# Mamba scan: B product kept in PSUM, C product moved to GpSimd, carries and resets rewritten

**Trace summary.** The page is one execution under the profiler, slowest core; times in us unless marked ns, Lnnn a source line. Parts: engine busy times, 40 slices in busy tenths (PEclk is TensorE's granted clock), DMA queues, the critical chain, the costliest instruction groups (busy, mean ns, idle before and its releaser), DMA issues.

```text
span 1671.8 us, 12912 instructions
## 1 busy us (share of the span) xinstructions
PE 1212.9 (73%) x3810; PEld 591.7 (35%) x3818; DVE 1173.4 (70%) x2595; ACT 606.2 (36%) x1086; POOL 395.3 (24%) x284
## 2 busy tenths in 40 slices
...
DMA packets 11269, 17.74 MB, mean 11 GB/s; under 512 B 1304, under 2 KB 7584, under 8 KB 10688
## 3 DMA queue, kind: packets, MB, share of 16 engines
...
## 4 chain that ended last, share of the span: by engine, by line
PE 31%; DVE 16%; ACT 4%; issue 2%; POOL 1%; POOLq 0%; DVEq 0%; ACTq 0%
PE bankE L1663 7%; PE bankE L1741 5%; PE bankE L1132 3%; DVE b_yt L1458 2%; PE bankS L1705 1%; DVE b_m L1417 1%; PE bankE L518 1%; PE bankS L1183 1%; DVE b_pT L1430 1%; DVE c_tw L1833 1%; PE bankE L544 1%; DVE b_pT L1240 1%; DVE b_xnS L1240 1%; PE bankS L1182 1%; PE bankS L1690 1%
## 5 line engine op out<-in xcount | busy, mean ns | idle before, releaser
L284 POOL TENSOR_TENSOR cv<-cv,hc 128x1024 f32<-128x1024 f32 x60 | 141.4, 2356 | 308.0 <-DVE hc L683 307.7
L676 DVE TENSOR_TENSOR_SCAN hs<-dA,carry,dbx 128x512 f32<-128x512 f32 x128 | 185.6, 1490 | 3.9 <-ACT dA L358 0.5
L1663 PE MATMUL bankE<-c_h,c_w 128*128 128x512 f32 x288 | 152.3, 611 | 9.5 <-DVE c_tw L1833 6.6
L1636 ACT ACTIVATE c_h<-bankE,C 128x512 f32<-128x512 f32 x144 | 98.8, 688 | 120.8 <-PE bankE L1741 120.5
L395 ACT ACTIVATE sg<-bankE,C 128x512 f32<-128x512 f32 x80 | 54.9, 687 | 176.7 <-PE bankE L518 176.7
L1833 DVE SCALAR_TENSOR_TENSOR c_tw<-bankE,C,wb_ready 128x512 f32<-128x512 f32 x32 | 24.0, 750 | 131.4 <-PE bankE L1663 131.4
L449 PE MATMUL bankS<-bc,sel 96*128 96x512 bf16 x64 | 31.0, 484 | 102.1 <-DVE hc L683 89.0
L1741 PE MATMUL bankE<-c_fH,c_w1H 128*128 128x512 f32 x144 | 101.4, 704 | 0.0
L358 ACT ACTIVATE dA<-dl,Aneg 128x512 f32<-128x512 f32 x128 | 81.1, 709 | 26.6 <-DVE hs L676 26.5
L488 PE MATMUL bankE<-h2T,wg 128*128 128x512 f32 x128 | 74.8, 668 | 18.8 <-ACT sg L380 18.8
L1532 POOL TENSOR_TENSOR c_acc<-c_acc,c_tw 128x512 f32<-128x512 f32 x32 | 40.7, 1271 | 191.0 <-DVE c_tw L1833 190.8
...
## 6 DMA issues: line engine op xcount, KB each, us to landing
...
```

The costliest lines, as they stand in the source:

```text
L284: pool.tensor_tensor(cv[:, :, :], cv[:, :, :], hc[:, k % 2, :, :], ALU.add).then_inc(s["y_acc"], 1)
L676: V.tensor_tensor_scan(hs[:, h, :], dA[:, (HV * k + h) % DA, :], dbx[:, h, :], carry[:, k, h:h + 1], ALU.mult, ALU.add).then_inc(s["scan_d ...
L1636: act.activation(h[:, n % 3, :], E[k % 2][:, :], ACT.Gelu_apprx_tanh, bias=col("b1_3", k)).then_inc(s["c_h"], 1)
L1663: pe.matmul(E[2][:, :], w2[:, k, :], h[:, n % 3, :], start=(f == 0), stop=(f == FB3 - 1)).then_inc(s["c_down"], 1)
```

**Old kernel.**

| | us |
|---|---|
| median of three runs | 1671.3 |
| the profiled execution | 1673.58 |
| its span | 1671.8 |
| PE busy | 1212.9 (73%) |
| VectorE (DVE) busy | 1173.4 (70%) |
| ScalarE (ACT) busy | 606.2 (36%) |
| GpSimd (POOL) busy | 395.3 (24%) |

**Task.**

```python
dt, Bm, Cm = jnp.split(xc @ W_xproj.T, [R, R + N], axis=-1)
delta = jax.nn.softplus(dt @ W_dt.T + b_dt)
A = -jnp.exp(A_log)
dA = jnp.exp(delta[..., None] * A)
dBx = delta[..., None] * Bm[:, :, None, :] * xc[..., None]

def step(h, t):
    dA_t, dBx_t, C_t = t
    h = dA_t * h + dBx_t
    return (h, jnp.einsum('ben,bn->be', h, C_t))
h0 = jnp.zeros((Bb, ED, N), x.dtype)
_, ys = jax.lax.scan(step, h0, (dA.transpose(1, 0, 2, 3), dBx.transpose(1, 0, 2, 3), Cm.transpose(1, 0, 2)))
y = ys.transpose(1, 0, 2) + D_skip * xc
y = y * jax.nn.silu(z)
return y @ W_out.T
```

**Modification.** The B product is written to PSUM banks 1 and 2 (bank 2 holds the B row that it reads) and scanned from there, the half in bank 2 first. The C row goes to bank 0, and ScalarE copies it to one of two SBUF buffers. GpSimd multiplies the states by it and adds the product to `cv`. The states have three buffers. The next B row is issued after the first scan of a step, not after the B product. Carries become a maximum of a column with itself, and resets at a batch end a memset, or nothing. The four S banks become one tensor. Some semaphores are merged, and ORDER is rearranged throughout (below only its first changed line).

```diff
-    aB3.0 aB4.0 aB2.0 aF1.1 aR1.0 aF5.1 aR3.0 aF6.1 aF2.1 aR4.0 aF0.1 aF7.1 aM0.0 aF3.1 aM1.0 aM2.0 aF8.1 aF4.1 aF9.1 aM3.0 aM4.0 aN0.1
+    aB3.0 aB4.0 aB2.0 aF1.1 aR1.0 aF5.1 aR3.0 aF6.1 aF2.1 aF0.1 aR4.0 aF7.1 aM0.0 aF3.1 aM1.0 aM2.0 aF8.1 aF4.1 aF9.1 aM3.0 aN0.1 aM4.0
...
+    LATER_FIRST = (1, 0)
...
-    dbx = sb("dbx", [P, HV, G])
-    hs = sb("hs", [P, HV, G])
-    hc = sb("hc", [P, 2, HV, G])
+    dbx = bank[:, 1:3, :]
+    HS = 3
+    hs = sb("hs", [P, HS, HV, G])
+    hc = sb("hc", [P, HV, G])
+    cb = sb("cb", [P, 2, G])
...
             elif p[0] == "o" and k > 0:
 
+                weigh_state(i, k, hc)
                 at_least(pool, s["hc_ready"], i, NS, k + 1)
-                if k > 1:
-                    at_least(pool, s["y_acc"], i, NS - 1, k - 1)
-                pool.tensor_tensor(cv[:, :, :], cv[:, :, :], hc[:, k % 2, :, :], ALU.add).then_inc(s["y_acc"], 1)
+                pool.tensor_tensor(cv[:, :, :], cv[:, :, :], hc[:, :, :], ALU.add).then_inc(s["y_acc"], 1)
+            elif p == "o0":
+                weigh_state(i, 0, cv)
...
+        def weigh_state(i, k, dst):
+            at_least(pool, s["scan_done"], i, HV * NS, HV * (k + 1))
+            at_least(pool, s["cb_ready"], i, NS, k + 1)
+            if k > 1:
+                at_least(pool, s["y_acc"], i, NS - 1, k - 1)
+            pool.tensor_tensor(dst[:, :, :], hs[:, k % HS, :, :], cb[:, k % 2, :].unsqueeze(1).to_broadcast([P, HV, G]), ALU.mult).then_inc(s["hc_ready"], 1)
...
+            elif p[0] == "N":
+                at_least(act, s["Cb_ready"], i, NS, k + 1)
+                at_least(act, s["hc_ready"], i, NS, k - 1)
+                act.activation(cb[:, k % 2, :], S[0][:, :], ACT.Copy).then_inc(s["cb_ready"], 1)
             elif p[0] == "A":
                 for t in range(8 * k, 8 * k + 8):
-                    n, h = divmod(t, HV)
+                    n, h = t // HV, LATER_FIRST[t % HV]
...
                 if k > 0:
-                    at_least(pe, s["hc_ready"], i, NS, k)
+                    at_least(pe, s["cb_ready"], i, NS, k)
                 else:
                     at_least(pe, s["delta_ready"], i, HV, HV)
-                pe.matmul(S[1][:, :], sel[:, NS + k, :], bc3[:, :], start=True, stop=True).then_inc(s["Cb_ready"], 1)
-            elif p[0] == "n" and k + 1 < NS:
-                at_least(pe, s["dbx_done"], i, NS, k + 1)
-                pe.matmul(S[0][:, :], sel[:, k + 1, :], bc3[:, :], start=True, stop=True).then_inc(s["Bb_ready"], 1)
+                pe.matmul(S[0][:, :], sel[:, NS + k, :], bc3[:, :], start=True, stop=True).then_inc(s["Cb_ready"], 1)
+            elif p[0] == "o" and k + 1 < NS:
+                at_least(pe, s["scan_done"], i, HV * NS, HV * k + 1)
+                pe.matmul(S[2][:, :], sel[:, k + 1, :], bc3[:, :], start=True, stop=True).then_inc(s["Bb_ready"], 1)
...
-                V.tensor_tensor(dbx[:, :, :], dx[:, :, :], S[0][:, :].unsqueeze(1).to_broadcast([P, HV, G]), ALU.mult).then_inc(s["dbx_done"], 1)
+                V.tensor_tensor(dbx[:, :, :], dx[:, :, :], S[2][:, :].unsqueeze(1).to_broadcast([P, HV, G]), ALU.mult).then_inc(s["dbx_done"], 1)
             elif p[0] == "n":
-                for h in range(HV):
-                    at_least(V, s["dA_ready"], i, HV * NS, HV * k + h + 1)
-                    if h == 0:
+                for q, h in enumerate(LATER_FIRST):
+                    at_least(V, s["dA_ready"], i, HV * NS, HV * k + q + 1)
+                    if q == 0:
                         at_least(V, s["dbx_done"], i, NS, k + 1)
-                    V.tensor_tensor_scan(hs[:, h, :], dA[:, (HV * k + h) % DA, :], dbx[:, h, :], carry[:, k, h:h + 1],
+                        at_least(V, s["hc_ready"], i, NS, max(0, k + 1 - HS))
+                    V.tensor_tensor_scan(hs[:, k % HS, h, :], dA[:, (HV * k + q) % DA, :], dbx[:, h, :], carry[:, k, h:h + 1],
                                          ALU.mult, ALU.add).then_inc(s["scan_done"], 1)
             elif p[0] == "o":
                 at_least(V, s["scan_done"], i, HV * NS, HV * (k + 1))
-                at_least(V, s["Cb_ready"], i, NS, k + 1)
-                if k > 2:
-                    at_least(V, s["y_acc"], i, NS - 1, k - 2)
-                V.tensor_tensor(cv[:, :, :] if k == 0 else hc[:, k % 2, :, :], hs[:, :, :],
-                                S[1][:, :].unsqueeze(1).to_broadcast([P, HV, G]), ALU.mult).then_inc(s["hc_ready"], 1)
-                inc(V.tensor_copy(carry[:, k, :], hs[:, :, G - 1]))
+                if not ends_batch(i):
+                    inc(V.tensor_tensor(carry[:, k, :], hs[:, k % HS, :, G - 1], hs[:, k % HS, :, G - 1], ALU.max))
             elif p == "B1":
-                wait()
-                inc(V.tensor_scalar(carry[:, :, :], carry[:, :, :], col_at("keep", i), None, ALU.mult))
+                if ends_batch(i):
+                    wait()
+                    inc(V.memset(carry[:, :, :], 0.0))
```

More of the change, by code:

```diff
@@ L43 @@
                   ("w", 1), ("u", 1), ("rot_a", 3), ("rot_b", 3), ("odd", 1), ("scale", 1), ("bias", 1),
-                  ("b1_3", (E3N + 1) * FB3), ("b2_3", E3N + 1), ("rb1", E1N), ("rb3", E3N), ("keep", NG), ("fresh", NG)):
+                  ("b1_3", (E3N + 1) * FB3), ("b2_3", E3N + 1), ("rb1", E1N), ("rb3", E3N)):
     COLS[_name] = (_at, _n)
@@ L47, with ends_batch @@
 NCOL = _at
+def ends_batch(g):
+    return g % GPB == GPB - 1
 class Chain:
@@ L85 @@
 TABLES = 33056
-MAMBA_END = 125920
+MAMBA_END = 130016
 KL_END = 124416
@@ L98 @@
[L98 to L137, removed]
@@ L138 @@
-    cO0.3 cO1.3 cO2.3
+    aB3.0 aB4.0 aB2.0 aF1.1 aR1.0 aF5.1 aR3.0 aF6.1 aF2.1 aF0.1 aR4.0 aF7.1 aM0.0 aF3.1 aM1.0 aM2.0 aF8.1 aF4.1 aF9.1 aM3.0 aN0.1 aM4.0
+    aA0.1 an0.1 ao0.1 aN1.1 an1.1 aM5.0 ao1.1 aN2.1 aM6.0 an2.1 aM7.0 ao2.1 aN3.1 aM8.0 aA1.1 an3.1 ao3.1 aN4.1 an4.1 aM9.0 ao4.1 aN5.1
+    aM10.0 aM11.0 an5.1 aM12.0 ao5.1 aN6.1 aM13.0 an6.1 aM14.0 aM15.0 aA2.1 ao6.1 aN7.1 aL1.0 an7.1 aL3.0 aL4.0 ao7.1 aN8.1 aL5.0 an8.1
+    aR2.0 ao8.1 aR5.0 aA3.1 aN9.1 aR6.0 an9.1 aU0.0 ao9.1 aN10.1 aU1.0 an10.1 aU2.0 ao10.1 aN11.1 aU3.0 aU4.0 aU5.0 an11.1 aU6.0 ao11.1
@@ new lines @@
+    aN12.1 aU7.0 aU8.0 an12.1 aU9.0 ao12.1 aN13.1 aU10.0 an13.1 aU11.0 ao13.1 aN14.1 aU12.0 aU13.0 an14.1 aU14.0 ao14.1 aN15.1 aU15.0 an15.1
+    aU16.0 aU17.0 aU18.0 aU19.0 aL2.0 ao15.1 aB1.1 aL6.0 aB3.1 aB4.1 aL7.0 aB2.1 aF1.2 aR1.1 aF5.2 aR3.1 aF6.2 aF2.2 aR4.1 aF0.2 aF7.2 aM0.1
+    aF3.2 aM1.1 aM2.1 aF8.2 aF4.2 aF9.2 aM3.1 aN0.2 aM4.1 aA0.2 an0.2 ao0.2 aN1.2 an1.2 aM5.1 ao1.2 aN2.2 aM6.1 an2.2 aM7.1 ao2.2 aN3.2
+    aM8.1 aA1.2 an3.2 ao3.2 aN4.2 an4.2 aM9.1 ao4.2 aN5.2 aM10.1 an5.2 aM11.1 ao5.2 aM12.1 aN6.2 an6.2 aM13.1 aM14.1 aM15.1 aA2.2 ao6.2
@@ new lines @@
+    aN7.2 aL1.1 an7.2 aL3.1 aL4.1 ao7.2 aN8.2 aL5.1 an8.2 aR2.1 ao8.2 aR5.1 aA3.2 aN9.2 aR6.1 an9.2 aU0.1 ao9.2 aN10.2 aU1.1 an10.2 aU2.1
+    ao10.2 aN11.2 aU3.1 an11.2 aU4.1 ao11.2 aN12.2 aU5.1 an12.2 aU6.1 ao12.2 aN13.2 aU7.1 an13.2 aU8.1 ao13.2 aN14.2 aU9.1 an14.2 aU10.1
+    ao14.2 aN15.2 aU11.1 an15.2 aU12.1 ao15.2 aU13.1 aU14.1 aB1.2 aU15.1 aB3.2 aU16.1 aB4.2 aU17.1 aU18.1 aU19.1 aL2.1 aB2.2 aF1.3 aF5.3
+    aL6.1 aF6.3 aL7.1 aR1.2 aR3.2 aF2.3 aF0.3 aR4.2 aF7.3 aM0.2 aF3.3 aM1.2 aM2.2 aF8.3 aF4.3 aF9.3 aM3.2 aN0.3 aM4.2 aA0.3 an0.3 ao0.3
@@ new lines @@
+    aN1.3 an1.3 aM5.2 ao1.3 aN2.3 aM6.2 an2.3 aM7.2 ao2.3 aN3.3 aM8.2 aA1.3 an3.3 ao3.3 aN4.3 an4.3 aM9.2 ao4.3 aN5.3 aM10.2 an5.3 aM11.2
+    ao5.3 aM12.2 aN6.3 aM13.2 an6.3 aM14.2 aM15.2 aA2.3 ao6.3 aN7.3 aL1.2 an7.3 aL3.2 aL4.2 ao7.3 aN8.3 aL5.2 an8.3 aR2.2 ao8.3 aR5.2 aA3.3
+    aN9.3 aR6.2 an9.3 aU0.2 ao9.3 aN10.3 aU1.2 an10.3 aU2.2 ao10.3 aN11.3 an11.3 aU3.2 ao11.3 aN12.3 aU4.2 an12.3 aU5.2 ao12.3 aN13.3 aU6.2
+    an13.3 aU7.2 ao13.3 aN14.3 aU8.2 an14.3 aU9.2 ao14.3 aN15.3 aU10.2 an15.3 aU11.2 aU12.2 ao15.3 aU13.2 aB1.3 aU14.2 aB3.3 aB4.3 aU15.2
@@ new lines @@
+    aU16.2 aB2.3 aU17.2 aU18.2 aU19.2 bP0.0 bP1.0 aL2.2 bP2.0 aL6.2 bP3.0 aL7.2 bP4.0 bK1.0 aR1.3 bK11.0 aR3.3 bK2.0 aR4.3 bK3.0 bK13.0
+    aM0.3 aM1.3 bK4.0 aM2.3 aM3.3 bK14.0 aM4.3 bK5.0 aM5.3 aM6.3 bK8.0 aM7.3 bK15.0 aM8.3 bK16.0 aM9.3 bK7.0 aM10.3 bK9.0 aM11.3 bK6.0
+    bK10.0 aM12.3 aM13.3 bK17.0 aM14.3 bK1.1 aM15.3 aL1.3 bK11.1 aL3.3 bK2.1 aL4.3 aL5.3 bK3.1 aR2.3 aR5.3 aR6.3 aU0.3 aU1.3 aU2.3 aU3.3
+    aU4.3 aU5.3 aU6.3 aU7.3 aU8.3 aU9.3 aU10.3 aU11.3 aU12.3 aU13.3 aU14.3 aU15.3 aU16.3 bK13.1 bK4.1 aU17.3 aU18.3 bK14.1 aU19.3 aL2.3
@@ new lines @@
+    aL6.3 aL7.3 bK5.1 bD0.0 bA0.0 bK8.1 bA10.0 bQ0.0 bK15.1 bQ1.0 bQ2.0 bK16.1 bQ3.0 bK7.1 bK9.1 bK6.1 bK10.1 bC0.0 bK17.1 bK1.2 bK11.2
+    bN0.0 bC1.0 bV0.0 bH0.0 bK2.2 bK3.2 bN1.0 bK13.2 bW0.0 bO0.0 bC2.0 bV1.0 bH1.0 bW1.0 bO1.0 bK4.2 bN2.0 bC3.0 bV2.0 bH2.0 bW2.0 bK14.2
+    bK5.2 bN3.0 bO2.0 bA0.1 bV3.0 bH3.0 bK8.2 bW3.0 bA10.1 bK15.2 bO3.0 bQ0.1 bA1.0 bQ1.1 bA11.0 bQ2.1 bK16.2 bA12.0 bQ3.1 bA3.0 bK7.2 bX0.0
+    bX1.0 bK9.2 bX2.0 bK6.2 bK10.2 bX3.0 bX4.0 bX5.0 bX6.0 bK17.2 bX7.0 bA2.0 bC0.1 bK1.3 bA13.0 bK11.3 bN0.1 bC1.1 bV0.1 bH0.1 bK2.3 bK3.3
@@ new lines @@
```

(22 more changed lines are left out.)

69 lines of the change are left out of this document (34 added, 35 removed).

**Effect.** Run time went down by 4.4%.

The kernel after takes 1598.93 us (median of four runs, 1592.28 to 1600.61), against 1671.43 us before. The ratio is 0.9564 with a 95% interval of 0.9528 to 0.9599. The profiled executions span 1590.5 and 1671.8 us, a difference of 81.3 us. The profiled execution of the kernel after is the quickest of its four (the others span 1596.7 to 1598.8 us), so the traces differ by some 9 us more than the medians. The forecast of 1600 us was met, but not all of its terms were.

A forecast was written before the change was run, and what follows sets the result against it. VectorE was taken to come closest to setting the time in the four scan groups, GpSimd becoming the first group's limit. Gains of 19 us (first group), 45 (other three) and 9 (resets) made 73: 1600 us, range 1550 to 1645.

The forecast's parts named there:

- counted the new order as nothing: In the rest of the program, 957 us, the work stays the same and its new order was counted as no gain.
- The scan stretched by its two SBUF inputs: In the state steps, scans fall from 1490 ns to 1250 to 1300 with dbx in PSUM, some 25 us over 128.
- GpSimd as the limit of the first group: In the first scan group, GpSimd's 4.7 us a step, where a whole step takes 5.9, limits the gain to 19 us.
- The interleaved groups: In the other three scan groups VectorE sheds about 26 us each; PE and in-order waits leave 15 each, 45 in all.
- The resets: The four carry resets of 2.34 us should cost little as a two-source operation or memset: 9 us gained.
- The carries: In each state step the carry was listed as a small copy on VectorE, with no size given.
- The way to the other side: In three groups the late B row stands behind expert matmuls, some 1.5 us a step: about 1690 us; chance of slower 0.07.

**Why the prediction was right, and which of its steps were not.**

**The cause.** The kernel went from 1671 to 1599 us by two changes that need each other. The new code makes a state step cheap: the scan reads its second input from PSUM, GpSimd takes the C product, and a ScalarE copy frees the C row's bank. The new table of pieces, the order in which every engine's program is issued, lets four in-order engines use it. With the new code and the old table the kernel took 1675.47 us; with the old code and the new table 1696.05 us; with both 1598.93 us. The table is thus worth 77 us on the new code and minus 25 us on the old. Nor does a part of the new code do with the new table: with the B product put back in SBUF the kernel took 1673.67 us, with the C product put back on VectorE 1661.59.

**The total was right, the place was not.** The forecast was 73 us, all of it from the four scan groups and the resets, and nothing from the rest. By the traces the scan groups gave 57.5 us, and the stretches behind them 24. In another execution, of a kernel that differs only in the form of the carry and takes the same time (1598.12 us), the scan groups gave 51.6. That the total came within 2 us of the forecast is therefore luck: too much was counted in the scan groups and nothing behind them. The step that failed is the one that counted the new order as nothing. Behind the scan it shortened the window-attention stretch from 394.7 to 374.7 us and the rest, the last layer's experts, from 320.1 to 316.1, and it did the same on the old code (374.6 and 316.0). In that stretch PE was busy 310 us at a granted clock of 0.85 before, and 288 us at 0.92 after, while VectorE kept its 311 us.

**The scan stretched by its two SBUF inputs: right.** Scans fell from 1490 to 1263 ns, in the range of 1250 to 1300 that was forecast. With the B product put back in SBUF they took 2044 ns, and the kernel 1673.67 us. The Trainium skill, in "SBUF — State Buffer" under "Who interferes with whom", says that a VectorE instruction with two SBUF inputs contends with a GpSimd instruction that reads SBUF, and that one with at most one SBUF input, outside the 2-port modes, does not. The trace agrees: 2.45 us for a pair beside GpSimd with one input in PSUM, 5.31 with both in SBUF.

**GpSimd as the limit of the first group: right in kind, off in size.** The forecast was 19 us from a step of 4.7 against 5.9; the step became 4.93 and the group gained 13.6. GpSimd's 4.7 us has a gap of 0.17 and some issue time in each step, so 16 steps give 16 us. Some 2.5 of them are lost at the group's end: GpSimd's last product and add stand between the last scan and VectorE's next instruction, for 6.2 us where it was 3.7. Nor is the offload what pays there: with the C product back on VectorE and the B product in PSUM, a step took 5.01 us and the group ended at the same 142.9 us.

**The interleaved groups: about the size, by another mechanism.** The forecast was 15 us each from less VectorE work, held back by PE. They gained 12.9, 10.5 and 20.5 (9.9, 8.4 and 19.6 in the execution with the other carry). Less VectorE work alone gave nothing: with the old table VectorE was busy 59 us less in them, and they took 8 us longer. On the new code, the wait that goes with the time is VectorE's on expert pieces that stand behind ScalarE's batch of eight dA: 28.8 us with the old table and 12.1 with the new. With the new table in the first halves of the groups alone it was 13.8 us, and 27 of the 77 us came back. PE's wait on the B row behind the first scan fell as well, from 44.1 to 15.8 us, but that is not enough: with expert pieces of the old table moved so that it fell to 15.5 us, the kernel took 1702.61 us. The other side of the pair is the C row: with the new table and the C product on VectorE, PE waited 75.6 us for that product, and the three groups took 593 us against 530 with the product on GpSimd.

**The resets: the cost right, the gain wrong.** The forecast took 9 us of time from the resets at the ends of the groups. Their busy time did go: the carry reset of 2.34 us became nothing in two groups and a memset of 0.085 in the other two. But in all four groups of the kernel before the reset ran beside the GpSimd add whose result VectorE's next instruction reads, and ended with it:

```profile
148.21 2.34 POOL L284 TENSOR_TENSOR cv<-cv,hc 128x1024 f32<-128x1024 f32 x1 [3.59 <-DVE hc L683]
148.25 2.34 DVE L688 TENSOR_SCALAR carry<-carry,C 128x32 f32<-128x32 f32 x1
150.59 1.42 DVE L692 SCALAR_TENSOR_TENSOR cv<-xc,C,cv 128x512 f32<-128x512 f32 x2
```

So taking it out could gain no more than some 0.04 us a group, and this term of the sum should have been nothing.

**The carries: missed.** The prediction took them as small. They rose from 0.16 to 1.24 us in the 32 state steps that have one. As a one-source copy they took 1.23 us and the kernel 1598.12, so neither form escapes GpSimd. Half of the carries stand in the first group, where GpSimd sets the pace anyway; what the other half cost no run shows.

**The way to the other side** was that PE would stand on the late B row and cost some 1.5 us a step. With the old table it partly came true: PE waited 44.1 us there, 0.9 us for each of the 48 interleaved steps, and the kernel took 1675 us. With the new table, in which a B row is followed at once by the C row and expert pieces mostly stand ahead of both, 15.8 us of the wait are left.

**What stays open.** The halves of the groups were tried apart and shortened the groups by 28 and 16 us against the old table; the whole table shortened them by 46 to 52, and the stretches from window attention on by 34 (404.3 and 320.1 us, to 374.7 and 316.1). With the new table in the second halves alone, 10 of the 16 us were given back between the scan and window attention, where the expert pieces that had been put off then ran. The kernel after puts off as many and gives nothing back (232.8 us), and which pieces do that was not isolated. It was not settled why the window-attention stretch with the old table takes some 404 us on the new code, in four kernels, against 394.7 on the old, nor whether the higher clock shortened this stretch or shorter waits raised the clock. The C product on GpSimd and ScalarE's copy of the C row were undone only together, so that the copy frees the bank is read from the waits.
